# A graph network kernel: order test inside the tile, node features loaded during the first convolution, chunk tables by TensorE sums

### What is the reference?

```python
def gmm_conv(x, edge_index, edge_attr, g, mu, sigma, root, bias):
    src, dst = (edge_index[0], edge_index[1])
    xj = (x @ g).reshape(n, k, cout)[src]
    d = edge_attr[:, None, :] - mu[None, :, :]
    w = jnp.exp(-0.5 * jnp.sum(d * d / (EPS + sigma[None] ** 2), axis=-1))
    msg = jnp.einsum('eko,ek->eo', xj, w)
    agg = jax.ops.segment_sum(msg, dst, num_segments=n)
    agg = agg / jnp.clip(cnt, 1.0)[:, None]
    return agg + x @ root + bias
...
h = jax.nn.elu(batch_norm(gmm_conv(x, ...), gam1, bet1))
h = batch_norm(gmm_conv(h, ...), gam2, bet2)
s = batch_norm(gmm_conv(x, ...), gams, bets)
x = _layernorm(x + jax.nn.elu(h + s))
# flow_fwd, flow_bwd: concatenated rows of both ends and 16 edge attributes
flow_total = jax.ops.segment_sum(_mlp([flow_fwd; flow_bwd]), [future; past], ...)
x = _layernorm(x + _mlp(flow_total))
```

### Which lines change?

Three parts lie ahead of the first gather or in its loop. The order test compares each row of dst with itself shifted by one inside the tile, and takes the next row's first element from a small load, `after`; the second, shifted load of all of dst is gone, and the copies to scratch stand early in SyncE's list with their waits moved to their users. The node features are loaded block by block in the first convolution's load loop. The chunk tables are held as 112 rows of 7 segments: comparisons in bf16 are summed and spread by TensorE, and the tables are written in place instead of through DRAM. Beside these, 33 of the weight loads are issued in `window_tables`, 17 by GpSimd and 16 by ScalarE, and the float copy of src is made there by ScalarE.

```diff
def edge_order:
             sp.dma_start(dst_i, dst.rearrange("(p t) -> p t", t=EP)).then_inc(dst_in, 16)
-            sp.wait_ge(last_set, 1)
-            sp.dma_start(nxt_i[0:P - 1, :], dst[1:1 + (P - 1) * EP].rearrange("(p t) -> p t", t=EP)).then_inc(nxt_in, 16)
-            sp.dma_start(nxt_i[P - 1:P, 0:EP - 1], dst[1 + (P - 1) * EP:E].rearrange("(p t) -> p t", p=1)).then_inc(nxt_in, 16)
-            sp.dma_start(src_i, src.rearrange("(p t) -> p t", t=EP)).then_inc(src_in, 16)
-
+            sp.wait_ge(after_set, 1)
+            sp.dma_start(after[0:P - 1, :], dst[EP:E].rearrange("(p t) -> p t", t=EP)[:, 0:2]).then_inc(after_in, 16)
             sp.wait_ge(pads, 5)
-            Xv = X[:, :].rearrange("p (b c) -> p b c", c=C)
-            sp.dma_start(Xv[:, 0:NB - 1, :], x[0:(NB - 1) * P, :].rearrange("(b p) c -> p b c", p=P)).then_inc(x_in, 16)
-            sp.dma_start(Xv[0:LAST, NB - 1, :], x[(NB - 1) * P:N, :]).then_inc(x_in, 16)
-
+            sp.dma_start(s_dst[E:E + 4 * CH].rearrange("(p t) -> p t", t=4 * T), pad_i[:, :]).then_inc(put, 16)
+            sp.dma_start(s_dst[0:E].rearrange("(r q) -> r q", r=P), dst.rearrange("(r q) -> r q", r=P)).then_inc(dst_copied, 16)
             sp.dma_start(s_src[E:E + CH].rearrange("(p t) -> p t", t=T), zero_i[:, :]).then_inc(put, 16)
-            sp.dma_start(s_dst[E:E + CH].rearrange("(p t) -> p t", t=T), pad_i[:, :]).then_inc(put, 16)
             flat = zeros[:, :, :].rearrange("p t c -> p (t c)")
             sp.dma_start(s_ea3[E:E + CH, :].rearrange("(p t) c -> p (t c)", t=T), flat[:, 0:T * D3]).then_inc(put, 16)
             sp.dma_start(s_ea16[E:E + CH, :].rearrange("(p t) c -> p (t c)", t=T), flat[:, 0:EA * T]).then_inc(put, 16)
             sp.dma_start(bwd_dram[E:E + CHS, :].rearrange("(p t) c -> p (t c)", t=TS), flat).then_inc(put, 16)
-
-
-            for to, of in ((s_dst, dst), (s_src, src)):
-                sp.dma_start(to[0:E].rearrange("(r q) -> r q", r=P), of.rearrange("(r q) -> r q", r=P)).then_inc(copied, 16)
+            sp.dma_start(src_i, src.rearrange("(p t) -> p t", t=EP)).then_inc(src_in, 16)
+            sp.dma_start(s_src[0:E].rearrange("(r q) -> r q", r=P), src.rearrange("(r q) -> r q", r=P)).then_inc(copied, 16)
             sp.dma_start(s_ea3[0:E, :].rearrange("(r q) c -> r (q c)", r=LONG_ROWS),
                          ea3.rearrange("(r q) c -> r (q c)", r=LONG_ROWS)).then_inc(copied, 16)
             sp.wait_ge(put, 5 * 16)
-            sp.wait_ge(x_in, 2 * 16)
             sp.wait_ge(flag_ready, 1)
-            sp.wait_ge(copied, 3 * 16)
...
-            nc.vector.memset(nxt_i[:, EP - 1:EP], PAD).then_inc(last_set, 1)
-            for tile in clear:
-                nc.vector.memset(tile, 0.0).then_inc(cleared, 1)
+            nc.vector.memset(after[:, :], PAD).then_inc(after_set, 1)
...
+            for tile in clear:
+                nc.vector.memset(tile, 0.0).then_inc(cleared, 1)
+            dve.wait_ge(dst_in, 16)
+            nc.vector.tensor_tensor(junk[:, 0:EP - 1], dst_i[:, 1:EP], dst_i[:, 0:EP - 1], ALU.is_lt).then_inc(falls, 1)
+            dve.wait_ge(after_in, 16)
+            nc.vector.tensor_tensor(junk[:, EP - 1:EP], after[:, 0:1], dst_i[:, EP - 1:EP], ALU.is_lt).then_inc(falls, 1)
+            dve.wait_ge(falls, 2)
+            nc.vector.tensor_reduce(viol[:, :], junk, AX.X, ALU.add).then_inc(order_seen, 1)
+
...
-            dve.wait_ge(dst_in, 16)
             dve.wait_ge(gaussians_in, 16 * len(gaussians))
+            dve.wait_ge(found, 1)
+            nc.vector.tensor_copy(flags[:, :], found_p[:, 0:1]).then_inc(flag_ready, 1)
...
def window_tables:
+        at_or_after = [sb1(f"at_or_after{q}", [SR, NCT], BF16) for q in range(SQ)]
...
-            pairs = s_dst[CH - 1:CH - 1 + (SEGS - 1) * CH].rearrange("(s q) -> s q", q=CH)[:, 0:2].unsqueeze(0)
-            sp.dma_start(ends[:, 1:2 * SEGS - 1].rearrange("o (s q) -> o s q", q=2), pairs).then_inc(read, 16)
-            sp.dma_start(ends[:, 0:1], s_dst[0:1].unsqueeze(0)).then_inc(read, 16)
-            sp.dma_start(ends[:, 2 * SEGS - 1:2 * SEGS], s_dst[E - 1:E].unsqueeze(0)).then_inc(read, 16)
-            sp.wait_ge(tables, 1)
-            put_tables(sp, tab_i, tab_f, (off_i, lower_i, upper_i, shift_i), less_first, rows, to_row, stored, reread)
+            sp.wait_ge(dst_copied, 16)
+            sp.dma_start(heads[:, :, :], s_dst[0:SR * SQ * CH].rearrange("(p q e) -> p q e", q=SQ, e=CH)[:, :, 0:2]).then_inc(read, 16)
+            sp.dma_start(ends[:, :, :], s_dst[CH - 1:CH - 1 + SR * SQ * CH].rearrange("(p q e) -> p q e", q=SQ, e=CH)[:, :, 0:2]).then_inc(read, 16)
...
+            for to, of in late_loads[:POOL_LOADS]:
+                pool.dma_start(to, of).then_inc(pool_weights_in, 16)
...
+            link(nc.vector.tensor_scalar(ends[:, :, :], ends[:, :, :], float(N - 1), None, ALU.min))
...
+            link(nc.vector.tensor_tensor(pace[:, :], less_begin[:, :], less_end[:, :], ALU.subtract))
+            link(nc.vector.tensor_scalar(pace_i[:, :], pace[:, :], by_block[0:SR, 0:1], None, ALU.add))
+            link(nc.vector.tensor_scalar(pace_h[:, :], pace_i[:, :], 1, None, ALU.arith_shift_right))
+            link(nc.vector.scalar_tensor_tensor(count[:, :], pace_h[:, :], 1.0, real[:, :], ALU.add, ALU.mult))
+            nc.vector.tensor_tensor_scan(upto[:, :], count[:, :], zero[:, :], 0.0, ALU.add, ALU.add).then_inc(counted, 1)
+            link(nc.vector.tensor_tensor(step[:, :], less_begin[:, :], less_next[:, :], ALU.subtract))
+            link(nc.vector.scalar_tensor_tensor(rise[:, :], count[:, :], -2.0, step[:, :], ALU.mult, ALU.add))
+            nc.vector.tensor_copy(rise_b[:, :, :], rise[:, :].unsqueeze(2).to_broadcast([SR, SQ, P])).then_inc(risen, 1)
...
+            link(nc.vector.tensor_scalar(upto[:, :], upto[:, :], ahead[0:SR, 0:1], None, ALU.add))
+            for q in range(SQ):
+                nc.vector.tensor_scalar(at_or_after[q][:, :], cid[0:SR, :], upto[:, q:q + 1], None, ALU.is_ge).then_inc(compared, 1)
+            put_turns(link, nc, loops, 0, total[:, 0:1], turn_i)
+
+            for h in range(2):
+                at = slice(h * HALF, (h + 1) * HALF)
+                dve.wait_ge(summed, h + 1)
+                link(nc.vector.scalar_tensor_tensor(win[:, at], cid[:, at], 2.0, rise_p[h][:, 0:HALF], ALU.mult, ALU.add))
+                nc.vector.tensor_scalar(win_i[:, at], win[:, at], less_begin0[:, 0:1], float(WINDOWS - 1), ALU.subtract, ALU.min).then_inc(placed, 1)
+                dve.wait_ge(placed, h + 1)
+                link(nc.vector.tensor_scalar(row_off[:, at], seg_p[h][0:1, 0:HALF], float(CH), float(E), ALU.mult, ALU.min))
+                link(nc.vector.tensor_scalar(row_upper[:, at], win_i[0:1, at], 1, None, ALU.arith_shift_right))
+                link(nc.vector.tensor_scalar(row_shift[:, at], win_i[0:1, at], 1, SHIFT, ALU.bitwise_and, ALU.logical_shift_left))
+                link(nc.vector.scalar_tensor_tensor(row_lower[:, at], row_shift[:, at], 1.0 / HW, row_upper[:, at], ALU.mult, ALU.add))
+
+        @block.scalar
+        def _(act):
+            for to, of in late_loads[POOL_LOADS:]:
+                act.dma_start(to, of).then_inc(weights_in, 16)
+            act.wait_ge(src_in, 16)
+            nc.scalar.activation(src_f, src_i, ACT.Copy).then_inc(floated, 1)
+            for h in range(2):
+                at = slice(h * HALF, (h + 1) * HALF)
+                act.wait_ge(placed, h + 1)
+                nc.scalar.activation(less_first[:, at], win_i[:, at], ACT.Copy, scale=-float(HW)).then_inc(drawn, 1)
+            act.wait_ge(floated, 1)
+            act.wait_ge(drawn, 2)
 
         @block.tensor
         def _(pe):
+            pe.wait_ge(counted, 1)
+            nc.tensor.matmul(small_p[0:SR, 0:1], strict[0:SR, 0:SR], upto[:, SQ - 1:SQ], start=True, stop=True)
+            nc.tensor.matmul(small_p[:, 1:2], ones[0:SR, :], upto[:, SQ - 1:SQ], start=True, stop=True)
+            nc.tensor.matmul(small_p[:, 2:3], ones[0:1, :], less_begin[0:1, 0:1], start=True, stop=True).then_inc(spread, 1)
+            pe.wait_ge(risen, 1)
+            for h in range(2):
+                at = slice(h * HALF, (h + 1) * HALF)
+                for q in range(SQ):
+                    if not h:
+                        pe.wait_ge(compared, q + 1)
+                    nc.tensor.matmul(seg_p[h][:, 0:HALF], ones_b[0:SR, :], at_or_after[q][:, at], start=(q == 0), stop=(q == SQ - 1))
+                    last = nc.tensor.matmul(rise_p[h][:, 0:HALF], rise_b[:, q, :], at_or_after[q][:, at], start=(q == 0), stop=(q == SQ - 1))
+                last.then_inc(summed, 1)
...
def order_edges:
+                nc.vector.tensor_copy(dst_f, dst_i).then_inc(floats, 1)
+                dve.wait_ge(floats, 1)
...
+                pool.wait_ge(dst_copied, 16)
+                pool.wait_ge(copied, COPIES * 16)
...
def gmm_sums:
-            turns(sp, turns_of(sp, loops, 0), load, bufs=BUFS)
+            if copies is not None:
```

(122 more changed lines are left out.)

62 lines of the change are left out of this document (25 added, 37 removed).

### What did one profiled run look like?

How to read it: one execution, slowest core, us unless ns; L and a number is a source line. 1 busy time by engine, 2 the same in 40 slices (tenths; PEclk the granted TensorE clock), 3 DMA queues, 4 the chain that set the end, 5 groups by cost and what they waited for, 6 DMA issues and landing times. The chain is left out here.

```text
span 17591.3 us, 272021 instructions
## 1 busy us (share of the span) xinstructions
PE 10503.8 (60%) x47182; PEld 7859.5 (45%) x47182; DVE 8641.2 (49%) x25191; ACT 3272.4 (19%) x10005; POOL 12134.6 (69%) x12750
## 2 busy tenths in 40 slices
PE   2545555544555555555666666666666666666698
PEld 2444444444444444444444444444444444444596
DVE  4555555556555555555433333334333333333485
ACT  1222222222000000001122222222222222222111
POOL 4777777774777777775477777777777777777500
PEclk8666666666555555555688888888888888888897
DMA  2111111112111111111111111111111111111253
GB/s 44 15 15 15 15 15 15 15 15 71 15 15 15 15 15 15 15 15 10 40 42 42 42 42 42 42 42 42 42 42 42 42 42 42 42 42 42 62 155 87
DMA packets 1841858, 629.25 MB, mean 36 GB/s; under 512 B 1581058, under 2 KB 1684546, under 8 KB 1840904
## 3 DMA queue, kind: packets, MB, share of 16 engines
q0 software_dynamic: 401408, 414.69, 10.6%
q1 hardware_dynamic: 1437326, 214.02, 7.8%
q10 hardware_dynamic: 3098, 0.29, 0.0%
HBM read 512.13 MB, written 149.54 MB: 38 GB/s over the span
## 5 line engine op out<-in xcount | busy, mean ns | idle before, releaser
L914 PE MATMUL conv_agg<-conv_wx,conv_hot 128*128 128x193 f32 (+1 forms) x12544 | 3938.8, 489 | 4009.2 <-DVE conv_wx L854 4009.2
L914 PEld LDWEIGHTS conv_agg<-conv_wx,conv_hot 128*128 128x128 f32 x12544 | 3262.3, 307 | 4685.1 <-DVE conv_wx L854 3540.4
L1285 POOL DMA_INDIRECT backward_rows<-flow_bwd,flow_idx x3136 | 3156.2, 1006 | 957.3 <-issue 954.7
L1296 POOL DMA_INDIRECT flow_qp<-qp_rows,flow_srci x3136 | 3011.6, 960 | 1116.0 <-issue 854.0
L822 POOL DMA_INDIRECT conv_rows<-h_rows,conv_srci x3136 | 2958.9, 944 | 1048.5 <-issue 913.2
L822 POOL DMA_INDIRECT conv_rows<-in_x,conv_srci x3136 | 2962.1, 945 | 1031.1 <-issue 937.1
L1443 PE MATMUL flow_hid_p<-flow_qp,ident 128*128 128x512 f32 x1568 | 1203.8, 859 | 1867.0 <-DMA flow_qp<-qp_rows,flow_srci 1865.7
L846 DVE TENSOR_TENSOR Z<-Z,conv_agg 64x193 f32 (+1 forms) x1568 | 518.8, 331 | 2775.3 <-PE conv_agg L914 2773.8
L854 DVE TENSOR_TENSOR conv_wx<-conv_rows,conv_wgt_p 128x768 f32<-128x768 f32 (+1 forms) x1568 | 1392.5, 888 | 529.3 <-DMA conv_rows<-h_rows,conv_srci 361.9
L1390 ACT ACTIVATE flow_hot_t<-flow_hot_p 128x512 f32<-128x512 f32 x784 | 468.2, 597 | 6133.4 <-PE flow_hot_p L1428 6133.4
L1419 PE MATMUL flow_sum_p<-flow_hot,flow_fwd 128*65 128x128 f32 x6272 | 1029.9, 317 | 824.9 <-ACT flow_fwd L1376 824.9
(11 more groups left out here) (248 smaller groups left out, 13554.6 us busy)
## 6 DMA issues: line engine op xcount, KB each, us to landing
bwd_rows<-backward_rows SPq DMA_DIRECT2D x436, 264.0 KB
conv_rows<-in_x,conv_srci POOLq DMA_INDIRECT x3136
conv_rows<-h_rows,conv_srci POOLq DMA_INDIRECT x3136
flow_qp<-qp_rows,flow_srci POOLq DMA_INDIRECT x3136
backward_rows<-flow_bwd,flow_idx POOLq DMA_INDIRECT x3136
conv_srci<-edges_src SPq DMA_DIRECT2D x1568, 2.0 KB
conv_dsti<-edges_dst SPq DMA_DIRECT2D x1568, 2.0 KB
conv_ea<-edges_ea SPq DMA_DIRECT2D x1568, 6.0 KB
```

The costliest lines, as they stand in the source:

```text
L914: last = nc.tensor.matmul(agg[u][:, 0:W], hot[u][:, j, :], wx[u][:, j, :], start=(j == 0), stop=(j == T - 1))
L1285: pool.indirect_dma_start(out=bwd_dram[:, :], out_offset=bass.IndirectOffsetOnAxis(ap=idx[u][:, j:j + 1].bitcast(U32), axis=0), in_=bwd[u] ...
L1296: pool.indirect_dma_start(out=qp[u][:, j, :], out_offset=None, in_=qp_dram[:, :], in_offset=bass.IndirectOffsetOnAxis(ap=srci[u][:, j:j + ...
```

### How long did it take before?

| what | value |
|---|---|
| time, median of 3 runs (lowest to highest) | 17593.59 us (17592.4 to 17593.71) |
| profiled execution, its own time | 17593.14 us |
| its span in the profile | 17591.3 us |
| busy: PE, DVE, ACT, POOL | 60%, 49%, 19%, 69% |
| granted TensorE clock, mean | 0.715 of full speed |

### What happened to the run time?

Run time went down by 0.64%.

The changed kernel takes 17483.12 us, the median of four runs (17475.57 to 17484.42), against 17593.0 us before (four runs, 17591.9 to 17593.71). The ratio is 0.9936 with a 95% interval of 0.9921 to 0.9951: 109.9 us less. The profiled execution took 17484.42 us and has a span of 17482.6.

The account below looks back on a forecast made before the run. The prediction took GpSimd's gather issue, one every 1.25 us, to set the pace; moving the first gather from 191.7 to 67 us saves about 124 us, giving 17470 us, 8 times in 10 between 17448 and 17500.

Parts of the forecast that it names:

- That the gathers set the pace and the lead is carried to the end: First convolution: GpSimd issues a gather every 1.25 us, so whatever is cut ahead of the first shortens the kernel one for one.
- That the stages behind keep their length: Stages behind the first convolution's gathers should keep their length and move with the start of the gathers.
- That the shifted load and the node features hold SyncE until 87 us: Ahead of the first gather, before the change: shifted second load of dst and node features hold SyncE until 87 us.
- That the reads for the tables land behind the copies, near 43 us, and the tables take some 20: Ahead of the first gather: two short reads queue behind the copies, landing near 43 us; about 45 table operations, some 20 us.
- the 40 of the forecast: Ahead of the first gather: the edge copies and the load of src should end near 40 us.
- its 6 us for src: Ahead of the first gather: some 6 us for src behind dst, added to the 26.8 us of the copies.
- The first gather near 67 us, 124 us less: First convolution: first gather near 67 us against 191.7, about 124 us less; near 55 or 95 in two other cases.
- The strongest way to the other side, that the 98 pieces of the node features hold the gathers and cost 245 us: First convolution's load loop: at two lost slots of 1.25 us per piece, 245 us lost against 124 won, 17715 us.

### Why the time came out near the forecast, and which step was wrong

**Main cause.** The kernel takes 109.9 us less (17483.12 against 17593.0) because the first gather starts at 69.6 us in place of 191.7, and the gathers behind it keep their pace. The largest part of these 122.1 us is the second, shifted load of dst, and of that load not its bytes but its shape. Put back alone it moves the first gather from 69.6 to 128.9 us. The same load cut into 112 and 15 rows moves it to 78.1 only. In one transfer its 127 rows kept the DMA share at 0.06 to 0.08 of 16 engines, about one engine, for over 20 us, at 25 to 29 GB/s; in two transfers, with the copies behind them, the share was 1.05 to 1.09 and the tile was in at 16.8 us in place of 71.3. The next largest part, 40.9 us, is the chunk tables. The Trainium skill, "DMA: Bandwidth & Descriptors", section "Why a DMA increments its semaphore by 16 and not by 1", says that a transfer uses the largest number of engines up to 16 that divides the outer dimension of both its sides, and names 127 partitions as a case of one engine. By that rule 112 rows take 16 engines and 15 rows 15. The trace agrees in the share, about one sixteenth with 127 rows and full with 112 and 15; the engines of each transfer by itself it doesn't show.

**How the 122.1 us divide.** 50.8 us are the single engine and 8.5 the bytes of the shifted load, net of a 6.2 us issue behind the small load that replaces it. The node features, on top of that load, are 12.0 (140.9 with both, 128.9 with one). From there to the 191.7 of the kernel before another 50.8 are left: 40.9 are what the old tables cost when they alone are put back, and 9.9 are what remains. The rows of the two kernels agree on the tables: from the landing of their reads to the first gather it takes 65.1 us before and 23.9 after. Most of the 9.9 lies ahead of the copies: the issue of the node features ends at 87.2 us in the kernel before, and at 77.6 in the one with both loads put back. The order of the other loads differs there, and no run took that apart.

**That the gathers set the pace and the lead is carried to the end.** Right for the long stages to within 3 us. The first convolution takes 3921.9 us before and 3922.8 after from its first to its last gather, and the lead is 122.2 us at the end of the second one. The flow stage lost 2.6 us.

**That the stages behind keep their length.** This step failed, by 11.4 us. It is most of what lies between the forecast of 17470 and 17483.12. Between the second convolution and the flow stage stands a stage of products on TensorE. Before, it spent about 21 us at half clock after the last gather, after the change about 53. A kernel with an idle fill ahead of the first convolution, which moved the first gather by 19.9 us and changed nothing else, had 26 us there and took only 11.8 us more. So the granted clock's rise doesn't simply move with the stage, and some 10 us can be won or lost there. How much of this is the start, and how much varies between runs of one kernel (up to 9 us in the time), stays open, with one trace for each kernel. The Trainium skill, "TensorE: Matmul & The Clock Gate", Part 1, section "What's actually happening", says that what the clock gate goes by runs free of the kernel's start, and that the transition point varies by half a microsecond either way for that reason. That the rise didn't move with the start fits the first; as to the second, the stretch before it varied by 32 us here, and the measurement decides.

**That the shifted load and the node features hold SyncE until 87 us.** True as a reading of the kernel before, but it doesn't say who costs what. The forecast didn't need that, as the change takes both loads away, so this gap did it no harm. The issue of the last block of the node features took 47.8 us there; with the shifted load gone it takes 10.6 us (and 6.0 for the blocks before it), and loading them ahead of the copies costs 11.0 us at the first gather and leaves 105.4 us of gain. Before the runs I had taken the long issue for the cost of the DMA being issued, and expected 45 to 50 us from loading them ahead of the copies; it was mostly a wait behind the shifted load.

**That the reads for the tables land behind the copies, near 43 us, and the tables take some 20.** Right. The copies ended at 41.4 us (12.3 and 29.1), near the 40 of the forecast, though its 6 us for src stand in none of the rows it cites. The reads were issued by 24.4 us and landed at 45.7, and the tables ended at 62.9, 17.2 us later. With the old tables alone put back the first gather came at 110.5.

**The first gather near 67 us, 124 us less.** It came at 69.6, 122.1 less.

**The strongest way to the other side, that the 98 pieces of the node features hold the gathers and cost 245 us.** It did not happen. In the 1000 us looked at GpSimd waited 4.6 us for the chunk loads, in 15 waits of 0.3 us, and the convolution grew by 0.9 us.

### What carries over to other kernels?

Before a load is moved or dropped for its long issue, look at the DMA share while it waits: here a share near one sixteenth was an earlier transfer of 127 rows, and cutting it into 112 and 15 gave nearly all of the gain, 50.8 of 59.3 us, with the same bytes. The gain ahead of the stages whose pace is set by the issue of gathers was carried through them nearly one for one. The stage bound by TensorE between them took 11.4 us of it through the moment at which the granted clock rises, so a forecast for such a kernel needs a range of some 10 us for that.

### What did the runs show of the hardware that was not expected?

- A transfer of 127 rows of 12.5 KB moved at 25 to 29 GB/s with a DMA share of 0.06 to 0.08, and small transfers behind it took up to 9.5 us to issue.
- The small load `after`, of 127 rows too, was followed by an issue of 6.2 us for a pad of 8 KB; with the load of 112 and 15 rows in its place the same issue took 0.38 us. No run removed that load alone.
- The granted clock stayed at half for 21 to 53 us after the last gather of the second convolution, with TensorE busy 10.00 of 10 us in the later part of the longest stretch, in kernels whose code for this stage is the same.
- The indirect scatters of the flow stage took 1037 ns on average in the kernel with only the old tables put back, against 1006 and 1007 in the kernels before and after, with a flow stage 91 us longer; why was not found.
